# Making the scan's rates one item ahead, with four rate buffers, in the second layer of a fused graph network

**Trace summary.** How to read it: one execution, slowest core, us unless ns; L and a number is a source line. 1 busy time by engine, 2 the same in 40 slices (tenths; PEclk the granted TensorE clock), 3 DMA queues, 4 the chain that set the end, 5 groups by cost and what they waited for, 6 DMA issues and landing times.

```text
span 3213.2 us, 42526 instructions
## 1 busy us (share of the span) xinstructions
PE 3048.8 (95%) x13504; PEld 1825.2 (57%) x13504; DVE 2725.7 (85%) x2408; ACT 2566.1 (80%) x3084; POOL 794.6 (25%) x600
## 2 busy tenths in 40 slices
PE   4999999999999999999999999999999999999865
PEld 4665555555565555555655555555556555565422
DVE  7988888888888888881049999999999999999987
ACT  5899999999999999994467777777777677677642
POOL 3400000000000000000014444544444444444454
PEclk7999999999999999999999999999999999999988
DMA  7566666666666666664667767777777677777522
GB/s 223 161 203 195 197 198 191 196 192 202 202 202 192 200 198 194 193 198 147 184 220 277 273 243 257 276 272 256 257 253 278 244 270 270 252 252 266 207 88 86
DMA packets 329555, 696.21 MB, mean 217 GB/s; under 512 B 13865, under 2 KB 48178, under 8 KB 313010
## 3 DMA queue, kind: packets, MB, share of 16 engines
q1 hardware_dynamic: 329394, 694.28, 66.4%
HBM read 684.79 MB, written 9.44 MB: 216 GB/s over the span
## 4 chain that ended last, share of the span: by engine, by line
PE 34%; issue 29%; ACT 16%; POOL 12%; DVE 6%; SPq 1%; DMA 1%; ACTq 0%; POOLq 0%; DVEq 0%
PE ps_layer L470 14%; POOL y L785 10%; PE ps_layer L1129 7%; ACT edge L275 7%; ACT edge L269 7%; PE ps_layer L458 6%; PE ps_layer L1115 4%; DVE hs L1063 2%; ACT edge L261 1%; DVE adj_slot L337 1%; POOL whole L796 1%; PE ps_layer L1172 1%; DMA adj_slot<-in_adj_dram 1%; PE ps_layer L1164 1%; ACT whole L964 1%
## 5 line engine op out<-in xcount | busy, mean ns | idle before, releaser
L470 PE MATMUL ps_layer<-edge,msg 128*128 128x512 f32 x2048 | 939.8, 603 | 34.7 <-DVE yt L349 33.3
L1129 PE MATMUL ps_layer<-whole,h 128*128 128x512 f32 x2048 | 971.4, 597 | 0.0
L964 ACT ACTIVATE whole<-ps_layer 128x512 f32<-128x512 f32 x1024 | 555.2, 594 | 457.1 <-PE ps_layer L1115 455.9
L343 DVE SCALAR_TENSOR_TENSOR edge<-edge 128x2048 f32<-128x2048 f32 x256 | 598.2, 2337 | 155.9 <-ACT edge L275 155.7
L785 POOL TENSOR_TENSOR y<-y,hc 128x1024 f32<-128x1024 f32 x224 | 528.1, 2357 | 746.0 <-DVE hc L1072 745.7
L1063 DVE TENSOR_TENSOR_SCAN hs<-da,state,ps_layer 128x512 f32<-128x512 f32 x512 | 626.3, 1265 | 60.0 <-ACT da L948 50.4
L1115 PEld LDWEIGHTS ps_layer<-ident,adj_slot 128*128 128x128 f32 x4096 | 478.0, 141 | 269.3 <-issue 254.3
L470 PEld LDWEIGHTS ps_layer<-edge,msg 128*128 128x128 f32 x2048 | 376.2, 193 | 420.3 <-issue 418.8
L337 DVE SCALAR_TENSOR_TENSOR adj_slot<-adj_slot 128x2048 f32<-128x2048 f32 x256 | 590.4, 2306 | 17.5 <-DMA adj_slot<-in_adj_dram 16.3
L458 PEld LDWEIGHTS ps_layer<-ident,adj_slot 128*128 128x128 f32 x4096 | 467.4, 143 | 176.0 <-issue 85.3
L1115 PE MATMUL ps_layer<-ident,adj_slot 128*128 128x128 f32 x4096 | 538.8, 275 | 8.1 <-issue 7.7
(11 more groups left out here) (94 smaller groups left out, 1448.8 us busy)
## 6 DMA issues: line engine op xcount, KB each, us to landing
adj_slot<-in_adj_dram SPq DMA_DIRECT2D x512, 1024.0 KB, 5.8
bc_sb<-bc_rows SPq DMA_DIRECT2D x128, 1024.0 KB, 6.6
x_both<-in_x_dram SPq DMA_DIRECT2D x16, 256.0 KB, 6.3
out_dram<-x_both SPq DMA_DIRECT2D x16, 256.0 KB, 6.2
og<-out_dram SPq DMA_DIRECT2D x16, 256.0 KB, 7.3
out_dram<-og SPq DMA_DIRECT2D x16, 256.0 KB, 12.0
bc_rows<-xp SPq DMA_DIRECT2D x16, 64.0 KB, 2.6
b_bc<-in_L_gnn_B_dram SPq DMA_DIRECT2D x1, 512.0 KB, 16.1
```

What stands on the lines that cost most here:

```text
L343: nc.vector.scalar_tensor_tensor(out=e, in0=e, scalar=2.0, in1=e, op0=ALU.subtract, op1=ALU.mult).then_inc(expo_done, 1)
L470: ins = nc.tensor.matmul(acc, msg[:, j, :], edge[:, k % EDGES, b * GR:(b + 1) * GR], start=(j == 0), stop=(j == N // P - 1))
L964: nc.scalar.activation(whole[:, k % 2, b, :], bank(b % 2), ACT.Identity).then_inc(kept, 1)
L1129: ins = nc.tensor.matmul(acc, h2[:, j, :], whole[:, k % 2, b, :], start=first, stop=last)
```

**Old kernel.**

- time, median of 3 runs: 3212.13 us (3211.46 to 3213.27)
- the profiled execution: time / span: 3214.94 us / 3213.2 us
- mean granted TensorE clock: 0.973 of full speed
- TensorE busy: 3048.8 us, 95%
- VectorE busy: 2725.7 us, 85%
- scalar engine busy: 2566.1 us, 80%
- GpSimd busy: 794.6 us, 25%

**Reference program.**

```python
# layer 1: weights = where(adj < 1, exp(-2 (1/adj - 1)^2), 0);  x = x + weights @ (relu(ln(x)) @ W + B)
# layer 2, on h = relu(ln(x)):
h = jax.nn.relu(adj @ x @ gcn_w + gcn_b)
mu = h.mean(-1, keepdims=True)
var = h.var(-1, keepdims=True)
h = (h - mu) * lax.rsqrt(var + EPS) * ln_g + ln_b
xz = h @ w_in
xc, z = (xz[:, :D_INNER], xz[:, D_INNER:])
xpad = jnp.pad(xc, ((D_CONV - 1, 0), (0, 0)))
xconv = sum((xpad[k:k + L] * conv_w[:, k] for k in range(D_CONV))) + conv_b
u = jax.nn.silu(xconv)
dbc = u @ w_xp
dt = jax.nn.softplus(dbc[:, :DT_RANK] @ w_dt + b_dt)
B = dbc[:, DT_RANK:DT_RANK + D_STATE]
C = dbc[:, DT_RANK + D_STATE:]
A = -jnp.exp(A_log)
dA = jnp.exp(dt[:, :, None] * A[None])          # the rates
dBu = dt[:, :, None] * B[:, None, :] * u[:, :, None]
def step(hst, inp):
    dAt, dBut, Ct = inp
    hst = dAt * hst + dBut
    return (hst, hst @ Ct)
_, ys = lax.scan(step, jnp.zeros((D_INNER, D_STATE), h.dtype), (dA, dBu, C))
y = (ys + u * D_skip) * jax.nn.silu(z)
return y @ w_out
```

**Modification.** The scalar engine makes the rates of item k+1 in step k, at the same place between the evictions; item 0 of a group is made at the end of step 15 of the step loop before, behind that step's preparation. The rates have four buffers instead of two, and their guard asks for the scan four items back instead of two.

```diff
+RATES = 4
 ...
-    da = sb("da", [P, 2, H, GR])
+    da = sb("da", [P, RATES, H, GR])
 ...
         def rates(g, par, k):
-            after(act, scanned, H * (K * (g - 2) + k - 1))
+            after(act, scanned, H * (K * (g - 2) + k - RATES + 1))
             if isinstance(g, int) and (g, k) == (2, 0):
                 act.wait_ge(a_ready, 1)
             if k == 0:
                 act.wait_ge(dt_ready, g - 1)
             for h in range(H):
-                nc.scalar.activation(da[:, k % 2, h, :], dt[:, par, h, :], ACT.Exp,
+                nc.scalar.activation(da[:, k % RATES, h, :], dt[:, par, h, :], ACT.Exp,
                                      scale=a_sb[:, h, k:k + 1]).then_inc(da_ready, 1)
 ...
                     if b == 1 and prep_in(g):
                         prep_mid(g, par, k)
-                    if b == 1 and items_in(g):
-                        rates(g, par, k)
+                    if b == 1 and items_in(g) and k + 1 < K:
+                        rates(g, par, k + 1)
 ...
                 if prep_in(g):
                     prep_last(g, par, k)
+                if k + 1 == K and items_in(g + 1):
+                    rates(g + 1, 1 - par, 0)
 ...
-                nc.vector.tensor_tensor_scan(hs[:, b, h, :], da[:, b, h, :], dbu[:, h, :],
+                nc.vector.tensor_tensor_scan(hs[:, b, h, :], da[:, k % RATES, h, :], dbu[:, h, :],
                                              state[:, k, h:h + 1], ALU.mult, ALU.add).then_inc(scanned, 1)
```

**After the run.** Change in run time: +0.19%.

The changed kernel takes 3218.78 us (median of 20 runs, 3213.26 to 3220.63); in the same rounds the kernel before takes 3211.94 us (median of 20, 3206.82 to 3216.59). The ratio is 1.0019, interval 1.0012 to 1.0025: slower by 4 to 8 us. The profiled execution after spans 3218.6 us against 3213.2, at the same mean granted clock, 0.973.

The account below looks back on a forecast made before the run. The prediction took TensorE and VectorE as nearly full and locked together, with VectorE limiting the last stretch. Near zero from steady groups plus about half of 6.8 us there gave 0 to 6 us off, likeliest 3: 3209 us, between 3200 and 3215.

Parts of the forecast that it names:

- The wait of VectorE for rates would vanish, and the next wait take its place: Steady groups: VectorE starts the step 14 scan 1.89 us earlier, then waits those 1.8 us for the logarithm; gain near zero.
- TensorE's wait for u: At the product of u, 16.7 us in twelve waits: about all an earlier VectorE could give back in this stretch.
- About half of the 6.8 us of waits for rates in the tail would come back: Last stretch, limited by VectorE: about half of 6.8 us of waits may come back, many being ties with its feed.
- the sum: Whole kernel: steady groups near zero, at most a few us, plus the last stretch; 0 to 6 us off, likeliest 3.
- the strongest other way: End of step 15: dt wait, then 1.33 us of rates, felt by TensorE at 15 boundaries; about 3232 us; slower 0.10.

**Why the prediction was wrong.**

The cause first. The kernel became slower, 3218.78 against 3211.94 us (1.0019, 1.0012 to 1.0025), because the rates of a group's first item now stand at the end of the group before, behind a wait for dt, and where that end is also the end of the body of the loop over groups, the scalar engine can make its jump back to the loop's head only afterwards. The jump shows as 3.6 to 3.8 us of issue before the first eviction of the next group, five times, and TensorE then stands for that eviction, 6.3 us in all. In the old kernel, moving only this one item and only at these ends costs about the same, 1.0016 (1.0007 to 1.0025); the change without the move at these ends takes 0.9998 (0.9989 to 1.0007); and keeping the change whole but writing the scalar engine's groups out, so that it has no jump, gives 0.9996 (0.9985 to 1.0007). Writing them out in the old kernel changes nothing (1.0000, 0.9991 to 1.0010).

Point by point:

- The wait of VectorE for rates would vanish, and the next wait take its place, since the scalar engine ends the softplus logarithm no sooner. This held. The wait fell from 39.6 us to 5.6 over twelve groups, 22.5 us now go to the logarithm, and 16.7 us (3.3 before), which the prediction had not named, to the sigmoid. TensorE's wait for u, through which alone the prediction let an earlier VectorE shorten this stretch, stayed at 16.5 us after 16.7. With the rates one item ahead, but the first item of a group made where it was, the kernel took 3213.88 us, 1.0000 of before (0.9991 to 1.0009).
- About half of the 6.8 us of waits for rates in the tail would come back; this term, which made up the 3 us of gain in the forecast, failed too. The waits fell to 1.4 us, but the two long ones (2.7 and 1.9 us) turned into waits for the sigmoid and the logarithm (2.8 and 1.7 us), as in the groups before, and the ties stayed, with the scan 0.2 us behind its own feed. From the last u to the end it took 118.6 us against 116.2. The 2.4 us more lie in the last pair of adds and the product behind it, with TensorE at its lower clock. In the profiles this time is 118.6 to 119.0 us in all four kernels that make the rates one item ahead and 116.1 to 116.2 in all three that do not, so this lead seems to cause it; with one execution of each that is not proven.
- This is the step that failed: the sum has no term for the first item's rates at the end of step 15, so TensorE was taken to lose nothing by them in the likely case; in the strongest other way it was to lose 1.33 us at each of 15 group ends, some 3232 us. That other way named the right place, but neither size fits. At the ends without a jump the wait of 1.1 us and the 1.33 us of rates disappear in the scalar engine's spare time, as they do at every end once the jump is taken out (3208.84 us). At the five ends with a jump the delay is not 1.33 us but 2.85 (at the first of them an eviction at 1952.65 instead of 1949.80), because 3.6 us of jump now follow the wait and the rates instead of running while TensorE is at its own jump. The prediction read the program's order on the scalar engine without its loop. In the trace of before the jump has no row: it lies inside an idle row of 2.9 us that names TensorE as the releaser. Why it fits into 2.9 us there and shows as 3.6 us afterwards stays open.
- The size. A stand of TensorE for the late eviction lengthens the time from one group's u to the next from 98.4 us to about 100.2, so five would be 9 us. The measured loss is 4 to 8 us. A likely reason is that in the profile of before four of the five are already at 100.0 to 100.3, from a fall of TensorE's granted clock to its lower level (0.53 in one such stretch) behind the jump, which the profile of the change has only once. How often that fall comes in the executions that were only timed is not known, so the loss cannot be split more finely than by its interval.

**What to carry to other kernels.**

Work put at the end of a loop's body stands ahead of the engine's jump. Before it is moved there, above all work that waits for another engine, look at what the engine does at the boundary now: an idle row that names another engine as the releaser can hide a jump of some 3 us. And follow a waiting engine to its next wait before counting the first as gain: here VectorE's 39.6 us of waits for rates all but vanished and came back as waits for the logarithm and the sigmoid.

**What the runs showed of the hardware.**

The scalar engine's jump back to the head of a body of two groups shows as 3.58 to 3.88 us of issue where it stands behind a wait for dt and the rates; where it is hidden, in the kernel before, the idle row over it is 2.8 to 3.1 us long. TensorE's jump shows as 1.4 to 3.0 us at the same boundaries and VectorE's as 1.1 to 1.4. The Trainium skill, on the page "Runtime: NRT & Kernel Launch", section "Instruction fetch mechanics", says that a taken branch whose target is outside the small window of held instructions forces a fetch of the target by DMA before the engine goes on, and that this is a reason to unroll. The runs agree in one point: the 3.6 us are gone when the scalar engine's groups are written out. The fetch itself is not shown: from 1944 to 1954 us, around the first jump, the instruction queues move five packets in the kernel before and five in the changed one, and they are not told apart by engine.

TensorE's granted clock fell to its lower level behind some of the jumps and not behind others; where it fell, that was 14 to 17 us after TensorE had stood for 1.4 to 2.3 us at the jump, and in the kernel before such a group took 100.0 to 100.3 us instead of 98.4. Stands of 1.4 to 1.6 us came without a fall as well: at the first jump of the kernel before, and at all five jumps in the profile of the change with the scalar engine's groups written out. There the clock fell in other places instead, as at 2254 us, where the group became 0.5 us longer (98.3 us instead of 97.8). What decides it stays open.
